# Second cross-attention: context and three weights handed over transposed in DRAM

### What is the reference?

```python
src_trans = jnp.einsum('bsf,of->bso', src, W_src) + b_src      # src: context (16, 256, 512)
tgt_trans = jnp.einsum('btf,of->bto', tgt, W_tgt) + b_tgt      # tgt: normalised x
src_trans = src_trans * src_mask[:, :, None]
tgt_trans = tgt_trans * tgt_mask[:, :, None]
src_key, src_val = jnp.split(src_trans, 2, axis=2)
# 8 heads of 32
scores = jnp.einsum('bthd,bshd->bhts', q, k) / np.sqrt(HEAD_DIM)
scores = jnp.where(src_mask[:, None, None, :] == 0, -jnp.inf, scores)
attn = jax.nn.softmax(scores, axis=-1)
tgt_update = jnp.einsum('bhts,bshd->bthd', attn, v).reshape(b, t, OUT_SIZE)
return jnp.einsum('btf,of->bto', jnp.concatenate([tgt, tgt_update], axis=2), W_out) + b_out
```

### What does the change do?

`turned()` lays out the context and the three weights with features on partitions before the launch, as four more inputs in DRAM. The kernel loads them straight into `c_ctxT`, `wsrcT`, `wtgtT` and `woutT`; `c_ctx` and the three raw weight tiles are gone, and so are the transposes and copies. The factor on `wtgtT`, which the ScalarE copy applied, becomes one VectorE instruction. The load of a batch's context, which waited for the turns of two batches earlier, now waits for the values of two batches earlier. The key matmuls wait for the load itself, and for bank 4 to be read.

```diff
         loads_c = [
-            (wsrc_raw[:], w_src.rearrange("(c p) f -> p c f", p=P)),
-            (wtgt_raw[:], w_tgt.rearrange("(c p) f -> p c f", p=P)),
-            (wout_raw[:], w_out.rearrange("(c p) f -> p c f", p=P)),
+            (wsrcT[:], w_src_turned), (wtgtT[:], w_tgt_turned), (woutT[:], w_out_turned),
...
             def stream_c(b, s):
-                need(sp, c_ctxT_ps, 2 * (b - 1))
-                sp.dma_start(c_ctx[s][:], ctx_dram[b]).then_inc(c_ctx_in[s], 16)
+                need(sp, c_v_ps, b - 1)
+                sp.dma_start(c_ctxT[s][:], ctx_turned[b]).then_inc(c_ctx_in[s], 16)
...
-            def ctxT_c(b, s, h, src=4):
-                need(act, c_ctxT_ps, 2 * b + 2 - h)
-                need(act, c_v_ps, b - 1)
-                nc.scalar.copy(c_ctxT[s][:, 2 * h:2 * h + 2, :].rearrange("p c t -> p (c t)"),
-                               bank[src + h][:]).then_inc(c_ctxT_ok, 1)
...
-            def turn_weights(slot):
-                for t in WT_AT.get(slot, ()):
-                    pe.wait_ge(s_wc, 16 * len(loads_c))
-                    both_free()
-                    need(pe, s_wT, t - 1)
-                    for q in range(4):
-                        raw, o, f, _ = weight_turns[4 * t + q]
-                        op = nc.tensor.transpose(bank[6 + t % 2][:, q * P:(q + 1) * P],
-                                                 raw[:, o, f * P:(f + 1) * P], ident[:])
-                    op.then_inc(s_wT_ps, 1)
...
-            def ctxT_c(b, s, h, dst=4):
-                need(pe, c_ctx_in[s], 8 * (b - s) + 16)
-                if not (isinstance(b, int) and b < 2):
-                    need(pe, (c_vraw, c_q_ok)[h], b)
-                for c in range(2):
-                    for k in range(TS):
-                        f = 2 * h + c
-                        op = nc.tensor.transpose(bank[dst + h][:, c * S + k * P:c * S + (k + 1) * P],
-                                                 c_ctx[s][:, k, f * P:(f + 1) * P], ident[:])
-                op.then_inc(c_ctxT_ps, 1)
-
             def k_c(b, s, dst=4, parts=range(DK)):
-                need(pe, c_ctxT_ok, 2 * b + 2)
+                if 0 in parts:
+                    need(pe, c_ctx_in[s], 8 * (b - s) + 16)
+                    if not (isinstance(b, int) and b < 2):
+                        need(pe, c_vraw, b)
...
             def xnT_c(b, s, dst=5):
                 need(pe, c_xn_ok, b + 1)
-                need(pe, c_ctxT_ok, 2 * b + 1)
+                need(pe, c_q_ok, b)
...
-            pe.wait_ge(s_wT, WT_BANKS)
-            ctxT_c(0, 0, 1, 5)
-            ctxT_c(0, 0, 0, 7)
+            pe.wait_ge(s_wc, 16 * len(loads_c))
+            both_free()
             xnT_c(0, 0, 6)
             slot_b(PAIRS - 1)
-            pe.wait_ge(c_ctxT_ok, 2)
+            pe.wait_ge(s_wq, 1)
...
+                v.tensor_scalar(wtgtT[:], wtgtT[:], SCALE, None, ALU.mult).then_inc(s_wq, 1)
```

More of the change, by code:

```diff
@@ L178, in build @@
           gc_w1, gc_b1, gc_w2, gc_b2, gc_w3, gc_b3, adaptive_range,
-          w_src, b_src, w_tgt, b_tgt, w_out, b_out, u1, v1, b1, u2, v2, b2, out):
+          w_src, b_src, w_tgt, b_tgt, w_out, b_out, u1, v1, b1, u2, v2, b2,
+          ctx_turned, w_src_turned, w_tgt_turned, w_out_turned, out):
     x_dram = x.rearrange("b (k p) d -> b p k d", p=P)
@@ L309, in build @@
         with ExitStack() as st:
[L310 to L314, removed]
             sb("c_first", [P, 4 * KB + KB // 2], F32, st)
@@ L331, in build @@
             c_stack[0] = sb("c_stack0", [MASK_ROW + 1 + SHIFTS, 2, QH, DK, S], F32R, st)
-            c_ctx = [sb(f"c_ctx{s}", [P, TS, DC], F32, st) for s in range(2)]
+            sb("c_third", [P, 2 * TS * DC], F32, st)
             c_ctxT = [sb(f"c_ctxT{s}", [P, FK, S], F32, st) for s in range(2)]
@@ L363, in build @@
         s_winT_ps, s_winT = sem("w_inT_in_psum"), sem("w_inT_ready")
-        s_wT_ps, s_wT = sem("weightT_in_psum"), sem("weightT_copied")
+        s_wq = sem("w_tgt_scaled")
         s_gate, s_scaled = sem("gates_ready"), sem("weights_scaled")
@@ L389, in build @@
         c_ctx_in = [sem(f"c_ctx_in{s}") for s in range(2)]
-        c_xn_ok, c_ctxT_ps, c_ctxT_ok, c_xnT_ps, c_xnTq_ok, c_xnT_ok = (sem("c_" + n) for n in (
-            "xn_ready", "ctxT_in_psum", "ctxT_copied", "xnT_in_psum", "xnTq_copied", "xnT_copied"))
+        c_xn_ok, c_xnT_ps, c_xnTq_ok, c_xnT_ok = (sem("c_" + n) for n in (
+            "xn_ready", "xnT_in_psum", "xnTq_copied", "xnT_copied"))
         c_k_ps, c_k_ok, c_q_ps, c_q_ok, c_v_ps, c_vraw, c_v_ok = (sem("c_" + n) for n in (
@@ L457, in build @@
         ]
[L459 to L464, removed]
         def scores(tc):
@@ L756, in _ @@
         def _(act):
-            def weights_turned(slot):
-                for t in WT_AT.get(slot, ()):
[L759 to L764, removed]
             def squares_a(b):
@@ L951, in slot_b @@
                     turned_b(group_of(p + 1, 1))
-                weights_turned(p)
-            def ctxT_c(b, s, h, src=4):
-                need(act, c_ctxT_ps, 2 * b + 2 - h)
-                need(act, c_v_ps, b - 1)
-                nc.scalar.copy(c_ctxT[s][:, 2 * h:2 * h + 2, :].rearrange("p c t -> p (c t)"),
-                               bank[src + h][:]).then_inc(c_ctxT_ok, 1)
             def xnTq_c(b, src=5):
@@ L1048, in body_c @@
                     probsT_c(b - 1, 1, 1)
-                if ahead:
-                    ctxT_c(b + 2, s, 1)
                 if not first:
@@ L1053, in body_c @@
                 v_c(b + 1, 1 - s)
-                if ahead:
-                    ctxT_c(b + 2, s, 0)
                 rows_c(b, 0)
@@ L1078, in _ @@
             slot_b(PAIRS)
-            ctxT_c(1, 1, 1)
-            ctxT_c(1, 1, 0)
             v_c(0, 0)
@@ L1391, in slot_b @@
                     turn_b(group_of(p + 1, 1), p + 1)
-                turn_weights(p)
             first_slot_b()
@@ L2121, with turned, features_first @@
           "L1_ffn_U1", "L1_ffn_V1", "L1_ffn_b1", "L1_ffn_U2", "L1_ffn_V2", "L1_ffn_b2"]
+def turned(inputs):
+    def features_first(a, chunks):
+        a = np.asarray(a)
+        axes = list(range(a.ndim - 2)) + [a.ndim - 1, a.ndim - 2]
+        a = a.transpose(axes)
+        a = a.reshape(a.shape[:-2] + (chunks, P, a.shape[-1]))
+        return np.ascontiguousarray(np.swapaxes(a, -3, -2))
+    return {"turned_ctx": features_first(inputs["ctx_2048"], FK),
+            "turned_w_src": features_first(inputs["L1_xattn_W_src"], FK),
+            "turned_w_tgt": features_first(inputs["L1_xattn_W_tgt"], DK),
+            "turned_w_out": features_first(inputs["L1_xattn_W_out"], 2 * DK)}
 def kernel(**inputs):
@@ L2133 @@
         args.append(nc.dram_tensor(f"in_{name}", a.shape, mybir.dt.from_np(a.dtype), kind="ExternalInput").ap())
+    for name, a in turned(inputs).items():
+        arrays[name] = a
+        args.append(nc.dram_tensor(name, a.shape, mybir.dt.from_np(a.dtype), kind="ExternalInput").ap())
     args.append(nc.dram_tensor("out_x", (B, S, D), F32, kind="ExternalOutput").ap())
```

### Where does the old version spend its time?

One profiled execution on the slowest core, in us unless ns is written; L12 is line 12 of the kernel. 1 busy time (PEld: TensorE's weight loads), 2 busy tenths in 40 slices (PEclk: granted clock), 3 DMA queues, 4 the chain that ended last, 5 costly groups with the idle time before them and its releaser, 6 DMA issues.

```text
span 696.1 us, 11909 instructions
## 1 busy us (share of the span) xinstructions
PE 657.9 (95%) x3653; PEld 457.6 (66%) x3653; DVE 428.5 (62%) x981; ACT 452.6 (65%) x1204; POOL 202.2 (29%) x299
## 2 busy tenths in 40 slices
PE   5988899999999999699999999999999997799997
PEld 3754555554544447588888888888888875556654
DVE  7973857777765548466767566556665685343522
ACT  7766665535555534667887787788778877646452
POOL 6574424210110012124442342333223230142110
PEclk9999999999999999899999999999999999999999
DMA  8721108501000004433344443433444430001112
GB/s 269 244 96 61 62 31 257 81 1 61 1 0 1 0 1 124 101 87 99 98 113 123 123 116 84 107 93 94 119 122 122 92 80 14 2 1 61 43 49 90
DMA packets 45809, 57.90 MB, mean 83 GB/s; under 512 B 13152, under 2 KB 24258, under 8 KB 45634
## 3 DMA queue, kind: packets, MB, share of 16 engines
q1 hardware_dynamic: 45762, 57.33, 30.4%
HBM read 27.46 MB, written 4.19 MB: 45 GB/s over the span
## 4 chain that ended last, share of the span: by engine, by line
PE 79%; SPq 6%; DVE 3%; ACT 3%; DMA 3%; issue 2%; POOL 2%; DVEq 0%; POOLq 0%; ACTq 0%
PE bank L1197 12%; PE bank L1502 7%; PE bank L1414 6%; PE bank L1432 6%; PE bank L1209 6%; SPq L531 5%; PE bank L1455 5%; PE bank L1645 4%; PE bank L1478 4%; PE bank L1441 4%; PE bank L1495 4%; PE bank L1173 3%; PE bank L1635 3%; PE bank L1177 2%; PE bank L1636 2%
## 5 line engine op out<-in xcount | busy, mean ns | idle before, releaser
L976 ACT ACTIVATE c_junk<-bank,c_nmx 128x256 bf16<-128x256 f32 x256 | 116.6, 470 | 9.3 <-DVE c_nmx L1971 9.2
L1971 DVE TENSOR_REDUCE c_nmx<-bank 128x4 f32<-128x1024 f32 x64 | 75.3, 1219 | 35.7 <-PE bank L1455 35.7
L1197 PE MATMUL bank<-b_o,cw 128*128 128x512 f32 x192 | 90.6, 603 | 1.8 <-ACT b_o L831 1.8
L998 ACT ACTIVATE c_pT<-bank 128x1024 f32<-128x1024 f32 x64 | 62.0, 1017 | 7.0 <-PE bank L1478 5.9
L807 ACT ACTIVATE b_h<-bank,cb 128x512 f32<-128x512 f32 x48 | 32.9, 687 | 51.1 <-PE bank L1197 51.0
L1096 ACT ACTIVATE d_h<-bank,b_col 128x512 f32<-128x512 f32 x64 | 39.6, 686 | 39.3 <-PE bank L1636 39.3
L1197 PEld LDWEIGHTS bank<-b_o,cw 128*128 128x128 f32 x192 | 34.2, 190 | 43.4 <-issue 39.7
L1414 PE MATMUL bank<-c_ctxT,wsrcT 128*128 128x256 f32 x256 | 62.1, 388 | 0.6 <-ACT c_ctxT L957 0.6
L1432 PE MATMUL bank<-wsrcT,c_ctxT 128*128 128x256 f32 x240 | 56.7, 379 | 0.0
L1478 PE MATMUL bank<-c_stack 99*128 99x256 f32 x256 | 47.8, 320 | 7.9 <-DMA c_stack<-c_rows 7.5
L1414 PEld LDWEIGHTS bank<-c_ctxT,wsrcT 128*128 128x128 f32 x256 | 48.6, 194 | 7.2 <-ACT c_ctxT L957 0.9
(11 more groups left out here) (202 smaller groups left out, 1383.0 us busy)
## 6 DMA issues: line engine op xcount, KB each, us to landing
c_stack<-c_parts SPq DMA_DIRECT2D x192, 128.0 KB
a_ctx<-in_ctx SPq DMA_DIRECT2D x16, 512.0 KB, 4.0
c_ctx<-in_ctx SPq DMA_DIRECT2D x16, 512.0 KB, 3.3
out_x<-x_sb SPq DMA_DIRECT2D x7, 512.0 KB, 2.9
x_sb<-in_x SPq DMA_DIRECT2D x3, 1024.0 KB, 11.0
mask_b<-in_mask_BxS_fk SPq DMA_DIRECT2D x1, 2048.0 KB, 12.4
x_sb<-in_x SPq DMA_DIRECT2D x2, 512.0 KB, 5.6
wsrc_raw<-in_L_xattn_W_src SPq DMA_DIRECT2D x1, 1024.0 KB, 7.1
```

The source lines that it names most:

```text
L976: op = nc.scalar.activation(c_junk[:, tc, j, :], scores(tc)[:, j, :], ACT.Exp, bias=c_nmx[hg][:, tc, j:j + 1], accum_out=c_sum[hg][:, tc, ...
L998: nc.scalar.activation(c_pT[hg][:, :, q * S:(q + 1) * S], scores(q), ACT.Exp).then_inc(c_pT_ok, 1)
L1197: op = mm(bank[2 * u + h][:], cw1[:, c, h * P:(h + 1) * P], b_o[n % LANES][:, c, :], start=c == 0, stop=c == DK - 1)
L1971: v.tensor_reduce(c_nmx[hg][:, tc, :], scores(tc), AXIS.X, ALU.max, negate=True)\
```

### What were the times without the change?

| | before |
|---|---|
| time, median of 3 | 698.98 us (698.74 to 701.0) |
| profiled execution: its span, the only time it has | 696.1 us |
| TensorE matmuls busy | 657.9 us, 95% |
| ScalarE busy | 452.6 us, 65% |
| VectorE busy | 428.5 us, 62% |
| chain that ended last: TensorE's share | 79% |
| context load of stage c, one batch of 512 KB, issue to landing | 3.3 us (median) |

### What was predicted before the run?

The prediction took TensorE alone to bound stage c's steady part; 10.1 us from bodies 1 to 13 plus 4.5 us ahead of the first keys made 14.6 us, so 698.98 - 14.6 = 684.4 us, range 681 to 688.5 us.

### Did it help?

Faster: a run takes 1.6% less time than it did.

The changed kernel takes 688.77 us (median of 4, 684.85 to 689.82) where the kernel before took 698.86 us (median of 4) beside it: 10.1 us less, ratio 0.9842, 95% interval 0.981 to 0.9875. The forecast was 684.4 us; the measured median is 0.3 us above the upper end of its range, 688.5, and 0.9842 of the 698.98 us that it started from is 687.9, inside it. Timed once more the changed kernel took 687.27 us against 699.11, ratio 0.9839 (0.9819 to 0.9858).

What follows compares the result with a forecast made beforehand.

Steps and rivals of the forecast that it cites:

- The turns stand in the chain, so time falls: Steady part of stage c: the chain is TensorE alone, so removing its turns shortens the period; 0.95 for over 0.3% faster.
- 0.88 us of turns for each batch, less 0.1 us of a new wait: 0.78: Stage c, each batch: two turns of 0.44 us go; update matmuls waiting for ScalarE's probabilities lose about 0.1 us.
- Stage b's end gives 4.5 us: Ahead of the first keys: weight turns of 3.1 to 4.4 us, a copy wait and batch 0's turns, together 4.5 us.
- Body 0 gives nothing: Stage c, body 0: the chain runs through VectorE, GpSimd and SyncE's queue, so its turns were not counted as gain.
- Bodies 1 to 13 all gain alike: Stage c: turns are on the chain in these 13 bodies, 11.4 us less 1.3 of waits, so 10.1 us.
- The context's load has time to land and shouldn't show: Stage c: the context's load takes 3.3 us and has more than a body's time to land, so no cost.
- The other side, a load that exposes 3.3 us in each batch: Load lands just before the keys in 13 bodies: 28.3 us slower, 727 us; 0.02 for slower by over 0.3%.

### Why was the prediction right in direction and 4.5 us too low?

The main cause of the outcome: the turns (transposes) of context and weights stood in TensorE's own chain, and taking them out shortens it. The time fell by 10.1 us, from 698.86 to 688.77. Part of the gain was lost in the early bodies of the second cross-attention, where 16,384-byte packets that load TensorE's unrolled program fell beside copies that its score matmuls wait for. The change is worth 14.0 us where less of TensorE's unrolled code has to be loaded during the second cross-attention: with TensorE in its hardware loop from batch 2 on instead of 6, the kernel before took 697.53 us and the changed one 683.53 on one chip. The forecast was 14.6.

- **The turns stand in the chain, so time falls.** Right. In the late bodies (8 to 13), where the chain is TensorE's alone, a batch went from 19.84 to 19.22 us.
- **0.88 us of turns for each batch, less 0.1 us of a new wait: 0.78.** The size was off: the late bodies gained 0.62. The new wait is 0.26 us, 0.17 at one half of the heads and 0.09 at the other, between the two traces. It is not the one named (update matmuls behind the probabilities) but one step ahead: the transposed scores overwrite a bank that ScalarE's exponentials have only just read, in one late body at 438.19 us behind an exponential that ends at 438.05.
- **Stage b's end gives 4.5 us.** Nearly, it gave 5.2 us: the first query matmuls start at 249.5 us instead of 254.7.
- **Body 0 gives nothing.** It gave 1.5 us. Eight copy issues of SyncE took 5.97 us instead of 7.47, since one that took 2.09 us in the kernel before isn't there. That one started at 284.68 us beside an instruction packet at 284.75; the changed kernel has no such packet between 259 and 297 us, so this part is luck of place.
- **Bodies 1 to 13 all gain alike.** This is the step that failed. Bodies 7 to 13 gained 5.0 us, bodies 1 to 6 lost 1.1. TensorE's chain is only just ahead of another loop: transposed scores free the operand buffer, SyncE's queue restacks keys and queries in 9.25 us, ending with a mask row, the copies land, the scores start. Without disturbance the last restack packet lands 1.7 us after the mask row's issue; in bodies 1 to 5 it landed after 2.5 to 3.3 us, beside a 16,384-byte instruction packet that started 0.7 to 1.6 us after that issue. TensorE waited 3.6 us there. The kernel before waited nothing in those bodies, where its packets came 3.9 to 10.2 us after the mask row; in bodies 6 and 7, where they came 0.7 us after it, it had taken 20.33 and 20.55 us instead of 19.84, so the loop could be seen in its trace. With TensorE looping from batch 2 on, the packets ended with body 3, the restack landed at 1.67 us from body 4 on, and those bodies took 19.06 to 19.24 us. By ratios that is worth 3.2 us (0.9839 without, 0.9793 with that loop, against the kernel before on each chip, with intervals that just meet).
- **The context's load has time to land and shouldn't show.** In the main right: cut to one partition (685.71 us beside 697.35, ratio 0.9815) or issued over 5 us later (686.18 us beside 687.27 for the unchanged one), the restack still landed late beside each instruction packet. Up to about 1 us of contention by that load remains possible.
- **The other side, a load that exposes 3.3 us in each batch.** It did not come about: the key matmuls never waited for it.

By the two profiled executions the sum comes out so, in us: 14.6 forecast, less 13 x 0.16 = 2.1 for a body's gain of 0.62 instead of 0.78, less 5.4 that bodies 1 to 6 took beyond six late ones, less 1.0 from body 14 on, plus 0.7 at stage b's end, 1.5 in body 0 and 1.2 that the kernel before had itself lost in bodies 6 and 7. That is 9.5, as the spans differ.

Two falls of TensorE's granted clock from 2.4 to 1.2 GHz are in this. One came after a 1.66 us wait for the restack, and eight query matmuls then took 3.25 us instead of 1.73; a second profile of the same kernel has no fall there. The other stretched seven matmuls at stage d's start from 0.24 to 0.43 us each; a fall at that place is in that second profile too.

The Trainium skill bears on this in Runtime: NRT & Kernel Launch, section "Instruction fetch mechanics": an engine's program is refilled in 16 KiB blocks of 256 instructions through a DMA queue of the sequencer's own. The trace agrees in the size, 16,384 bytes, and in the queue of its own. The section calls the cost of crossing a block "mostly hidden". Measured here it was hidden where no restack stood beside it (bodies 1 to 5 of the kernel before took 19.84 to 19.85 us, like its late ones) and not where one did, and the measurement decides.

What stays open: which DMA engine a packet holds is not in the records. That the restack's few last packets wait behind it on one engine is argued; their times fit it, as in body 1 the first of the last four starts 2.50 us after the mask row's issue, the instruction packet ends at 2.52, and the four run one behind the other until 3.32. The Trainium skill's page DMA: Bandwidth & Descriptors, section "Queues, rings and completion order", says that each engine goes round-robin between the queues it has work for; no run here shows that by itself. Why the packets stand just behind the mask row's issue in the changed kernel, and mostly not before, is open too: with 48 satisfied waits added to TensorE's program in body 0, six of them still stood at 0.06 to 0.82 us.

### What carries over to other kernels?

Work taken from the engine that sets the period is worth its length only down to the next loop, so measure that loop's slack first: here it was the buffer's way from its last reader through the queue and the landing. An estimate of its slack after the change is 3.10 - 1.67 - 0.89 = 0.5 us: mask issue to scores in an undisturbed body, less the last packet's end, less the time from that end to the scores where they did wait (311.59 to 312.48 us). Compare unrolled bodies with looped ones in the same trace; where the unrolled ones are slower, look for instruction packets beside the DMA that a body waits for. A longer hardware loop on the engine with the most instructions gave back about 3 us here, with intervals that just meet, and nothing clear of the noise before the change, when only two of the packets fell beside a restack.

### What was not expected of the hardware?

A single instruction packet of 16,384 bytes, about 1 us on its DMA engine, went with a group of twelve 128 KB copies landing 0.8 to 1.6 us later (1.7 to 2.5 to 3.3 us after the mask row's issue), with the DMA engines' mean share at 44%. Without the packets they landed at 1.7 us again. Mean traffic said nothing of it: the late bodies had 42% and no delay. Beside such a packet single copy issues of SyncE took up to 2.1 us instead of 0.4 to 0.8 as well; whether the packet causes that is not shown.
